# ScalarE's eviction order and SyncE's store order in a two-layer graph attention kernel

## The edit

On ScalarE the two evictions of the result (chunk T-4) are moved from before the terms' eviction to behind the first gate's. On SyncE the store of the result is moved behind the exchange of the terms. No operation is added or removed.

```diff
# SyncE, step
                 if on(2):
                     load_adj1(T, par, on, 2)
+                if on(2):
+                    exchange(T, par, on, 2)
                 if on(4):
                     i, tok = par, offset(T, 4)
                     wait(sp, s_res, T, on, 4, 2, 2)
                     sp.dma_start(out[bass.ds(tok, C), :].rearrange("(g p) n -> p g n", p=P),
                                  res[i][:, :, :]).then_inc(s_out[i], 16)
-                if on(2):
-                    exchange(T, par, on, 2)
# ScalarE, step
                 tanh(T, par, on, 1)
-                result(T, par, on, 0)
-                result(T, par, on, 1)
                 terms_high(T, par, on)
                 probs1_out(T, par, on, 0, 0)
                 probs1_out(T, par, on, 0, 1)
                 probs1_out(T, par, on, 1, 0)
                 probs1_out(T, par, on, 1, 1)
                 gate_out(T, par, on, 0)
+                result(T, par, on, 0)
+                result(T, par, on, 1)
                 gate_out(T, par, on, 1)
                 gate_out(T, par, on, 2)
```

## What the kernel has to compute

```python
x = _layernorm(x + layer0(x, adj))        # masked softmax attention, 6 heads of 64
# layer 1, 12 heads of 32
h = jnp.einsum('bnd,ade->bane', x, W)
th = jnp.tanh(h)
attn_src = jnp.einsum('bane,aeo->bano', th, w_src)
attn_dst = jnp.einsum('bane,aeo->bano', th, w_dst)
attn = leaky_relu(attn_src + jnp.swapaxes(attn_dst, 2, 3), 0.2)
attn = softmax(jnp.where(~adj, -999.0, attn))
feat_out = elu(jnp.einsum('banm,bame->bane', attn, h) + b)
gate = sigmoid(x @ H_w.T + H_b)
x = _layernorm(x + gate * feat_out + (1.0 - gate) * x)
```

## Where the time went without the edit

| what | value |
|---|---|
| time, median of 3 (lowest to highest) | 986.81 us (984.87 to 986.87) |
| the profiled execution: its time, its span | 987.06 us, 984.5 us |
| busy share of the span: TensorE, VectorE, ScalarE, GpSimd | 91%, 74%, 63%, 53% |
| TensorE's mean granted clock, as a share of full speed | 0.965 |
| chain of waits, by engine: TensorE, issue, GpSimd | 47%, 21%, 20% |

### Profiler output for the unedited kernel

The page is one execution under the profiler, slowest core; times in us unless marked ns, Lnnn a source line. Parts: engine busy times, 40 slices in busy tenths (PEclk is TensorE's granted clock), DMA queues, the critical chain, the costliest instruction groups (busy, mean ns, idle before and its releaser), DMA issues.

```text
span 984.5 us, 33474 instructions
## 1 busy us (share of the span) xinstructions
PE 892.7 (91%) x13094; PEld 809.3 (82%) x13094; DVE 727.2 (74%) x1229; ACT 619.7 (63%) x1256; POOL 521.8 (53%) x467
## 2 busy tenths in 40 slices
PE   4899999999999999999999999999999999996541
PEld 4788999888899898989898898888989898995531
DVE  2446787777888777778888787788878777886653
ACT  4345777666676776666667676666667666674442
POOL 4335655556556555565665555655655556544221
PEclk9999999999999999999999999999999999997675
DMA  7201121111111111111111111111111110100000
GB/s 206 82 22 38 40 58 57 56 56 37 36 39 51 55 55 55 55 37 37 35 55 55 55 55 55 37 36 36 55 55 55 55 55 21 39 22 4 23 21 33
DMA packets 51614, 47.40 MB, mean 48 GB/s; under 512 B 18800, under 2 KB 51440, under 8 KB 51568
## 3 DMA queue, kind: packets, MB, share of 16 engines
q1 hardware_dynamic: 51568, 46.76, 16.4%
HBM read 32.58 MB, written 14.16 MB: 47 GB/s over the span
## 4 chain that ended last, share of the span: by engine, by line
PE 47%; issue 21%; POOL 20%; DVE 5%; ACT 5%; DMA 0%; ACTq 0%; POOLq 0%; SPq 0%; DVEq 0%
PE pair L877 13%; PE pair L879 11%; PE pair L878 11%; POOL a L441 5%; PE pair L893 3%; POOL xl L403 3%; POOL xb L422 3%; POOL s L409 2%; POOL rstd L453 2%; PE pair L1030 2%; ACT p1T L586 2%; POOL a L446 2%; PE pair L958 2%; PE pair L927 1%; PE pair L971 1%
## 5 line engine op out<-in xcount | busy, mean ns | idle before, releaser
L441 POOL TENSOR_TENSOR a<-a,st 128x768 f32<-128x768 f32 x64 | 114.6, 1790 | 201.6 <-DVE st L759 201.6
L877 PE MATMUL pair<-xh,wq_hi 128*128 128x256 f32 x288 | 88.0, 305 | 20.4 <-POOL xl L403 13.0
L604 ACT ACTIVATE res<-pair,shift,rstd 128x384 f32<-128x384 f32 x64 | 39.6, 669 | 97.4 <-POOL shift L461 97.4
L781 DVE SCALAR_TENSOR_TENSOR u<-el,b_neg,pair 128x384 f32<-128x384 f32 x64 | 36.4, 612 | 83.2 <-ACT el L598 83.2
L877 PE MATMUL pair<-x1h,hw_hi 128*128 128x256 f32 x288 | 87.4, 304 | 10.0 <-DVE terms L735 7.7
L503 ACT ACTIVATE qT<-pair,bq_col 128x256 f32<-128x256 f32 x96 | 45.7, 476 | 72.5 <-PE pair L879 72.4
L879 PE MATMUL pair<-xh,wq_lo 128*128 128x256 f32 x288 | 81.1, 281 | 0.0
L877 PEld LDWEIGHTS pair<-xh,wq_hi 128*128 128x128 f32 x288 | 54.8, 190 | 32.0 <-issue 30.5
L878 PE MATMUL pair<-xl,wq_hi 128*128 128x256 f32 x288 | 81.0, 281 | 0.0
L877 PE MATMUL pair<-xh,wk_hi 128*128 128x256 f32 x288 | 81.0, 281 | 0.0
L878 PE MATMUL pair<-xl,wk_hi 128*128 128x256 f32 x288 | 80.7, 280 | 0.0
(11 more groups left out here) (128 smaller groups left out, 3142.5 us busy)
## 6 DMA issues: line engine op xcount, KB each, us to landing
xt<-x_feat SPq DMA_DIRECT2D x32, 384.0 KB, 3.4
xtok<-x_tok SPq DMA_DIRECT2D x32, 384.0 KB, 3.2
out<-res SPq DMA_DIRECT2D x32, 384.0 KB, 2.5
terms_scratch<-terms SPq DMA_DIRECT2D x96, 16.0 KB
adj<-adj_heads SPq DMA_DIRECT2D x32, 32.0 KB, 3.1
adj<-adj_nodes SPq DMA_DIRECT2D x64, 16.0 KB, 2.7
sum_left<-terms_scratch SPq DMA_DIRECT2D x64, 12.0 KB
sum_right<-terms_scratch SPq DMA_DIRECT2D x32, 24.0 KB
```

What stands on the lines that cost most here:

```text
L441: pool.tensor_tensor(a1_part(part), a1_part(part), stat1(0, part), ALU.subtract).then_inc(s_sub1, 1)
L604: act.activation(res[par][:, g, :].rearrange("p (f h n) -> p h f n", h=2, n=N), rows_of(g), ACT.Identity, bias=shift[:, g:g + 1], scale=rs ...
L781: dve.scalar_tensor_tensor(tokens_of(u, g), tokens_of(el, g), b1_neg1[:, :], six(bank[2 + g]), ALU.add, ALU.max).then_inc(s_u1, 1)
L877: pe.matmul(out_ap, lh, rh, start=(k == 0), stop=False)
```

## Expected

TensorE, busy 91% of the span, was taken to bound the loop. Removing waits of 9.1 + 6.8 = 15.9 us, with small extras and new short waits about cancelling, took 986.8 us to about 971 us, within 963 to 981.

## On the chip

The edit saved 2.3% of the run time.

With the change the kernel takes 963.15 us (median of 4, 962.19 to 965.29), beside 986.03 us for the kernel before (median of 4, 984.87 to 986.87): a ratio of 0.977, 95% interval 0.9755 to 0.9784, or about 23 us less. The profiled execution has a span of 960.2 us against 984.5.

The account below looks back on a forecast made before the run.

Parts of the forecast that it names:

- The cause: In the loop, ScalarE's order costs TensorE's weight loads 9.1 us at the terms' low half, 6.8 us at the first gate.
- The fit of the result behind the first gate: On ScalarE, the moved result ends 0.4 us before TensorE's attention product overwrites its banks, less in the other kind of chunk.
- the other side: Result ends too late for TensorE's banks: some 0.6 us wait in each of 32 chunks, 990 us; slower had chance 0.06.
- The sum: TensorE's weight loads in the loop, 100 to 900 us, regain 9.1 + 6.8 = 15.9 us.
- the restarts: TensorE's restarts after waits: saving them adds a little, and new short waits for the result take about as much.
- a little: Chunks outside the 100 to 900 us window, with restarts saved, add a small unsized gain.
- The store behind the exchange costs nothing: On SyncE, the exchange gets its terms over a microsecond earlier and nothing soon needs the store: no cost.

## Looking back

### Why the prediction was right, and what its sum lacked

The forecast was 971 us, within 963 to 981, faster with a chance of 0.87. Measured were 963.15 us, 23 us less than before, at the very edge of the range: inside it by 0.15 us, with runs from 962.19 to 965.29 us. The mechanism was right; that the number fell inside the range was luck.

- **The cause, right.** It said that ScalarE's result, waiting for GpSimd's shift, held back the terms and the first gate, on which TensorE waits. This is the main cause: with the result behind the first gate both waits are gone, and the loop is 19.07 us shorter. It is shown by putting each half of the change back. With ScalarE's move alone the time from the first gate product to the attention product fell from 3.63 and 4.44 us in two neighbouring steps to 3.27 and 3.29, as with the whole change. With SyncE's move alone it stayed at 3.61 and 4.46, and the kernel took 987.17 us. The Trainium skill, "PSUM — Partial Sum Buffer", section "Engine vs sequencer instructions", states that ScalarE's queue is strictly first in, first out; the trace of before agrees: in the step looked at ScalarE sat idle 3.49 us ahead of the result, the last 0.63 of them with the terms ready.
- **The fit of the result behind the first gate, right.** It said that the result would end 0.4 us before TensorE wants its banks, by less in the other kind of step. It ends 0.33 us before in both kinds of step, and the new waits did not come. The risk named as the other side was real: one place further back, behind the second gate, each step waits 0.76 us for the result and the kernel takes 987.26 us, all of the gain returned.
- **The sum, too small.** It added the idle time of the weight loads, 9.1 + 6.8 = 15.9 us, and set the restarts off against short new waits. This step failed in size. Over the 24 steps of the loop the kernel lost 19.07 us. Start to start, the stretch from the first gate product to the attention product shortened by 1.19 us in the 13 steps that had waited for terms and gate and by 0.35 in the 11 that had waited for the gate alone, 19.3 us together; the rest of the loop took 0.2 us more. The idle rows hold less than a wait costs: 0.28 us of the gate's 0.35 (6.8 us over 24). In one such step the matmul behind the wait starts 0.23 us late (0.34 us after the one before it, where running matmuls start 0.11 apart), and the three matmuls that begin with it take 0.46 us where running ones take 0.34. And the new waits that were to cancel the restarts were not there.
- **The drain, missed.** Behind the loop 3.75 us more were saved, where the sum had counted "a little". Waits for the exchanged rows (4.3 to 1.8 us) and for the terms (1.1 us to none) shrank there, but others grew by 2.4 us, so how the 3.75 us divide stays open.
- **"The store behind the exchange costs nothing", right but half the story.** The forecast judged SyncE's move as harmless beside ScalarE's. The runs show that it is worth nothing alone and that ScalarE's move can't do without it: with the store left ahead of the exchange, the store waits for the later result, the rows for the logits come late in every step (70.8 us of waits), TensorE's granted clock falls to 0.50 for some 3 us or more 26 times, and the kernel takes 1070.92 us, 8.6% more than before.

What stays open: why GpSimd's shift is later in every step of the loop than in the unrolled step with the same operations. That it is 0.8 us later still in 13 of the 24 steps, the ones that waited for the terms, goes with a slow operation on GpSimd, told in the last section. Both were read from the traces only.

### What to carry to other kernels

On an engine that works in order, an operation that waits for another engine's late result belongs behind those whose inputs are ready and on which the bounding engine waits; but every move has a far end, so look up who overwrites what the moved operation reads. When an operation moves back, follow its own consumer: a store that stands ahead of a transfer on the same queue hands the delay on. Read what a wait costs from start to start around it, with the restart, and compare the stretch with a step that doesn't lose it.

### What the runs showed of the hardware that was not expected

In the kernel with ScalarE's move alone, a wait of TensorE of 1.83 us was followed, less than 2 us after work had resumed, by some 3 us at a granted clock of 0.50, the 1.2 GHz level. That came 26 times between 160 and 950 us. The kernel after, without such waits, kept 1.00 through its loop, and so did the kernel with a wait of 0.76 us in each step.

GpSimd's power of one and the same 128x2 tile (line 453) took 0.69 to 0.70 us in some steps and 1.32 to 1.51 us in others. What ran beside it tells the two apart. In all 75 slow ones of the six traces, VectorE's product of the first probabilities (line 774, both operands in SBUF) had begun before the power or together with it, and the power ended 0.56 us after that product did. In the 117 others it began at least 0.026 us after the power, or did not run beside it. Timelines of two neighbouring steps of the kernel before:

```profile
516.43 0.70 POOL L453 TENSOR_TENSOR rstd<-ve,power 128x2 f32<-128x2 f32 x1
516.46 0.97 DVE L774 TENSOR_TENSOR a<-a,st 128x768 f32<-128x768 f32 x1
...
543.98 0.95 DVE L774 TENSOR_TENSOR a<-a,st 128x768 f32<-128x768 f32 x1
544.16 1.33 POOL L453 TENSOR_TENSOR rstd<-ve,power 128x2 f32<-128x2 f32 x1
```

The power feeds the shift, which is 0.8 us later against the first gate product in the second of these steps. Up to 900 us, 13 powers of the kernel before are slow, in the same 13 steps that waited for the terms; with SyncE's move alone both counts are 16, again in the same steps. So in the loop the wait for the terms came only where the power was slow. That line 774 holds it up is read from this timing; no run moved the one against the other.
